# Two norms of x moved to earlier stages and halved by ScalarE, beta, router and weight pieces in other groups

## The chip, the cores and the metric

The kernel runs on one core of a Trainium2 chip. The metric is the time of one execution on the device in microseconds (us), the median of three runs. The engines are PE (TensorE: matmuls), DVE (VectorE), ACT (ScalarE), POOL (GpSimd) and SP (SyncE, which here only issues DMAs). Each runs its own instructions in the order in which they are written; semaphores order the engines among each other.

## The reference

The input x is 16 batches of 256 x 1024 in float32, ctx is 16 x 256 x 512. Two residual steps follow each other, both scaled by the tanh of a gate:

```
x = x + tanh(g_xattn) * attn(layernorm(x), ctx, masks)
x = x + tanh(g_ffn)   * ffn(layernorm(x))

attn(x, y):  q = WS(wq) y + bq;  k = WS(wk) y + bk;  v = WS(wv) x + bv       WS: rows of the weight made mean 0, variance 1
             s = softmax(q k^T / SCALE) for 8 heads of 32 channels, over the channels (32 x 32 scores a head)
             out = WS(wo) (s v) + bo + x;  norm of out over the channels, * gamma + beta, * mask
ffn(x):      p = softmax(x wr^T); the best two of 8 experts, gates = their shares
             h = silu(silu(x w1^T) w3^T) w2^T;  row indices_k gets + gate * h    (rows 0 to 7 alone receive anything)
```

The weights w1, w3 and w2 are 1024 x 1024. Because the gates' indices point at only eight rows, w2 is applied once at the end to eight accumulated rows.

## The kernel before, in words

The 16 batches go in 8 pairs. Every product that needs more than one half's accuracy is made of float16 halves (hi and lo): three matmuls hi*hi, hi*lo, lo*hi in place of one in float32.

**Passes.** After a prologue of some 113 us (the attention of pair 0, the weights' norms and scales) eight passes follow, j = 0 to 7. Pass j runs the feed-forward part of pair j in 16 groups (`group(j, g)`): groups 0 to 7 make 128 rows each of h1 = silu(x w1^T), groups 8 to 15 of silu(h1 w3^T); a group is 24 matmuls of 128x512 on PE (L665), then tanh (ACT, L899), a product (DVE, L1344), the hi half (ACT, L905) and the lo half (DVE, L1349). In the same groups the attention of pair j+1 runs as 15 stages: stage s lies in group s+1 and comes before the group's ffn on ACT and DVE (`attention(ja, g - 1)`), except for what `attention_late` has, which comes behind it. So a stage's work that is late holds up the feed-forward work behind it on the same engine, and the other way round. Pass 7 has no attention. A pass of the steady part (pass k from 1 on) starts at about 264 + 127.5 (k - 1) us. PE mixes the tiny matmuls of attention between the big ones, so that it waits only where a result of another engine is late.

**The stages** (b = 0, 1 are the two batches of the pair, q = 2j + b):

- 0, 2: q and k of b (matmuls L539; DVE `qk_out` L1292; ACT `q_scaled` L842), then scores (PE, L548).
- 1, 3: `softmax` of b on DVE (L1202 to L1218) with the exponential on ACT (L847). 2, 3: POOL `bias_part` (L432), bo times the mask into `ub`.
- 3, 4: `t1_high` on ACT (L858) and `t1_low` on DVE (L1297) split a 128x512 product that PE takes up at L573; `ln1` on DVE: statistics of x (L1176, L1182), then its coefficients on POOL (`coefs`, L369 to L381).
- 4, 5: `normed` on ACT, behind the group's ffn: x times its coefficients, two operations 128x1024 in float32 (L793); `m_high` (L851), `m_low` (L1191), `cb` (L854, from PE L558 on).
- 5, 6: `bias_tiles` on DVE (L1227, eight tiles 128x256), `x_high` on DVE (L1187: the hi half of x, 128x2048), `x_low` on POOL (L396: the lo half).
- 7, 8: PE transposes x (L595) and multiplies it (L599) for 8 token tiles; DVE `attention_out` (L1243, L1247, L1238) empties the banks and takes statistics, four banks in turn; POOL `values` makes the coefficients of the second norm (`coc`), and `add_beta` (L412, L415, two halves an instance, four instances a pair) adds beta times the mask to x.
- 8, 9: ACT `v_normed` (L864), PE transposes (L612) back to x. 9 to 14: the second layernorm, and x leaves for DRAM, from where it comes back transposed as the tokens of the next pass.

**The router.** 64 + 64 matmuls of 16 columns (L674) after group ROUTER[0] on PE, the best two on DVE behind group ROUTER[1] (L1355 to L1370), an exponential on ACT (L910), the gates on DVE ahead of the ffn of group ROUTER[2] (L1375 to L1396). ROUTER is (1, 2, 3); the gates are first used in group 8.

**The weights in pass 0.** w1 and w3 reach PE as 16 blocks of 128 rows in float16 halves, transposed. A block is a piece: `w_high(i)` on ACT (L831, 128x1024), `w_low(i)` on DVE (L1156), then a `turn` on SP (L293), two transposing DMAs hi and lo. The staging area has five slots of 128x1024 hi and lo; `w_slot(i)` gives slot and use, and piece i waits until the piece before it in its slot has been turned. Pieces 0 to 4 are made in the prologue, the others in the groups of pass 0 by `w_blocks(g)`, between the attention part and the group's ffn, on ACT and DVE alike. SP issues in its own order; the x of pair 1 (`load_x(1)`, L261, two loads of 1 MB, after the store of x of pair 0 has left) stands ahead of the turns of blocks 8 to 15.

Where such an order is written out, the key lines are:

```python
            def group(j, g, ja=None, w3=False, jn=None):
                if ja is not None and g > 0:
                    attention(ja, g - 1)
                if w3:
                    for i in w_blocks(g):
                        w_high(i)
```

## Time and profile before

| | us |
|---|---|
| three runs | 1136.23 median (1135.97 to 1136.84) |
| the profiled execution | 1137.7, its span 1135.8, so 1.9 lie around the span |
| busy in the span | PE 1043.5 (92%), DVE 805.0 (71%), ACT 469.9 (41%), POOL 415.6 (37%) |
| mean granted TensorE clock | 0.974 |
| prologue, pass 0, passes 1 to 6, pass 7 | 0 to 113, 113 to about 264, 127.5 each, from 1036 |

The profiled execution is 1.5 us above the median of the runs. The page's busy time of PE counts a stage's matmuls as they overlap; in a steady pass PE stands still for about 3 us of 127.5. The granted clock is 1.00 in the steady passes; it is lower in the first 112 us (0.82) and in parts of pass 0.

### The profile page before, as it was taken

How to read it: one execution, taken by the hardware profiler on the slowest of the kernel's cores; microseconds unless marked ns; L12 is line 12 of the kernel's file. 1: busy time of each engine (PE TensorE's matmuls, PEld its weight loads, DVE VectorE, ACT ScalarE, POOL GpSimd, SP SyncE). 2: the span in 40 equal slices, each digit the busy share in tenths (PEclk: the TensorE clock that was granted, in tenths of full speed). 3: DMA queues.
4: the chain of work that ended last, by engine and by line, in shares of the span. 5: the costliest groups of instructions: out<-in, count | busy, mean ns of one | idle time of the engine just before them, and what ended most of it. 6: DMA issues, size and time to landing. Idle time of an engine off the chain costs nothing.

```text
span 1135.8 us, 17656 instructions
## 1 busy us (share of the span) xinstructions
PE 1043.5 (92%) x6502; PEld 594.8 (52%) x6502; DVE 805.0 (71%) x1915; ACT 469.9 (41%) x714; POOL 415.6 (37%) x498
## 2 busy tenths in 40 slices
PE   4672898999999999999999999999999999999998
PEld 2461454645555455645555455645555455644452
DVE  5987688975798668975798668975798668963221
ACT  4378344263335424263335424263336424262341
POOL 2493015831267014831267014831167015820000
PEclk9786889999999999999999999999999999999999
DMA  8705983153002700153002600162002600063000
GB/s 306 193 20 107 217 205 46 38 147 114 1 20 87 191 0 0 37 149 109 0 18 92 185 0 0 37 157 101 0 18 97 181 0 0 0 166 132 1 1 2
DMA packets 129377, 90.20 MB, mean 79 GB/s; under 512 B 103135, under 2 KB 112933, under 8 KB 129341
## 3 DMA queue, kind: packets, MB, share of 16 engines
q1 hardware_dynamic: 127280, 88.16, 28.1%
q10 hardware_dynamic: 2060, 1.58, 0.5%
q8 instruction: 20, 0.33, 0.1%
q14 instruction: 17, 0.13, 0.0%
HBM read 47.75 MB, written 16.81 MB: 57 GB/s over the span
## 4 chain that ended last, share of the span: by engine, by line
PE 55%; DVE 21%; POOL 9%; ACT 6%; issue 6%; DMA 2%; SPq 1%; POOLq 0%; ACTq 0%; DVEq 0%
PE bank L665 39%; PE bank L539 6%; DVE ub L1227 5%; POOL xbuf L415 3%; POOL mtmp L412 3%; POOL coc L376 2%; DVE ub L1247 2%; PE bank L548 2%; DVE bst L1176 2%; DVE ub L1243 2%; ACT ub L864 2%; PE bank L612 1%; ACT h_hi L905 1%; DVE x_hi L1187 1%; DVE act_t L1344 1%
## 5 line engine op out<-in xcount | busy, mean ns | idle before, releaser
L665 PE MATMUL bank<-xt_hi,w1b 128*128 128x512 f16 x1024 | 326.4, 381 | 1.8 <-DMA xt_lo<-mrow 1.2
L665 PE MATMUL bank<-w3b,h_hi 128*128 128x512 f16 x1024 | 304.5, 379 | 0.0
L665 PE MATMUL bank<-xt_lo,w1b 128*128 128x512 f16 x512 | 194.9, 381 | 0.0
L665 PE MATMUL bank<-w3b,h_lo 128*128 128x512 f16 x512 | 194.0, 379 | 0.0
L899 ACT ACTIVATE act_t<-bank,fs 128x512 f32<-128x512 f32 x128 | 86.9, 679 | 191.3 <-PE bank L665 191.3
L1349 DVE SCALAR_TENSOR_TENSOR h_lo<-act_t,h_hi 128x512 f16<-128x512 f32 x128 | 98.8, 772 | 91.7 <-ACT h_hi L905 91.7
L665 PEld LDWEIGHTS bank<-xt_hi,w1b 128*128 128x128 f16 x1024 | 100.5, 98 | 116.9 <-issue 3.7
L905 ACT ACTIVATE h_hi<-act_t 128x512 f16<-128x512 f32 x128 | 80.8, 631 | 193.8 <-DVE act_t L1344 193.8
L1344 DVE SCALAR_TENSOR_TENSOR act_t<-act_t,bank 128x512 f32<-128x512 f32 x128 | 86.6, 676 | 100.6 <-ACT act_t L899 100.3
L665 PEld LDWEIGHTS bank<-w3b,h_hi 128*128 128x128 f16 x1024 | 98.0, 98 | 76.0
L432 POOL TENSOR_TENSOR ub<-bo_b,mcur 128x512 f32<-128x512 f32 x64 | 65.4, 1051 | 189.7 <-DVE dg L1202 176.9
L369 POOL TENSOR_TENSOR co<-mv,minus 128x2 f32<-128x2 f32 x32 | 10.1, 316 | 227.6 <-DVE mv L1182 146.4
L396 POOL TENSOR_TENSOR x_lo<-xbuf,x_hi 128x512 f16<-128x512 f32 x64 | 80.6, 1290 | 32.1 <-DVE x_hi L1187 27.5
L539 PE MATMUL bank<-wqk_hi,x_hi 128*128 128x512 f16 x256 | 86.7, 384 | 0.5 <-DVE x_hi L1050 0.5
L415 POOL TENSOR_TENSOR xbuf<-xbuf,mtmp 128x512 f32<-128x512 f32 x64 | 81.7, 1276 | 5.0
L665 PEld LDWEIGHTS bank<-w3b,h_lo 128*128 128x128 f16 x512 | 50.0, 98 | 60.5
L864 ACT ACTIVATE ub<-ub,coc 128x256 f32<-128x256 f32 x128 | 64.7, 589 | 38.8 <-POOL coc L381 38.8
L665 PEld LDWEIGHTS bank<-xt_lo,w1b 128*128 128x128 f16 x512 | 50.3, 98 | 55.0 <-issue 0.6
L1292 DVE SCALAR_TENSOR_TENSOR ub<-bank,ysc,qkb_b 128x512 f32<-128x512 f32 x64 | 46.6, 748 | 44.8 <-PE bank L539 44.8
L599 PE MATMUL bank<-m_hi,x_hi 128*128 128x256 f16 x256 | 71.2, 278 | 0.0
L599 PE MATMUL bank<-m_lo,x_hi 128*128 128x256 f16 x256 | 71.0, 277 | 0.0
L599 PE MATMUL bank<-m_hi,x_lo 128*128 128x256 f16 x256 | 70.8, 277 | 0.0
(197 smaller groups left out, 1792.8 us busy)
## 6 DMA issues: line engine op xcount, KB each, us to landing
xbuf<-in_x_dram SPq DMA_DIRECT2D x16, 1024.0 KB, 8.7
out_dram<-xbuf SPq DMA_DIRECT2D x16, 1024.0 KB, 4.4
x_lo<-in_ctx_dram SPq DMA_DIRECT2D x16, 512.0 KB, 3.4
mrow<-in_mask_dram SPq DMA_DIRECT2D x16, 512.0 KB, 4.5
w1b<-in_w_dram SPq DMA_DIRECT2D x8, 512.0 KB, 6.7
w3b<-in_w_dram SPq DMA_DIRECT2D x8, 512.0 KB, 7.8
xbuf<-in_w_dram SPq DMA_DIRECT2D x1, 4096.0 KB, 13.7
xt_hi<-x_hi SPq DMA_TRANSPOSE x32, 3.4
```

The lines of the kernel that those rows point to most:

```text
L396: ins = pool.tensor_tensor(x_lo[:, b, n, at], xs[b][:, n, at], x_hi[:, b, n, at], ALU.subtract)
L415: pool.tensor_tensor(xa[b][:, c, h], xa[b][:, c, h], mtmp[:, :], ALU.add)\
L432: ins = pool.tensor_tensor(u[b][:, tt, :], bo_b[:, :].unsqueeze(1).broadcast_to([P, 2, S]), m1c[:, b, tt].unsqueeze(2).broadcast_to([P, 2, ...
L539: mm = pe.matmul(bk[t][:, :], left[b][:, c, P * t:P * t + P], right[:, c, :], start=n == 0, stop=n == 5)
L599: mm = pe.matmul(bk[:, S:2 * S], left[:, b, c, P * t:P * t + P], right[:, b, c, :], start=n == 0, stop=n == 5)
L665: mm = pe.matmul(bk[:, :], left, right, start=d == 0 and n == 0, stop=d == FT - 1 and n == 2)
L864: act.activation(u[b][:, t, :], u[b][:, t, :], ACT.Identity, bias=coc[:, 3, t:t + 1], scale=coc[:, 2, t:t + 1]).then_inc(sm["v_ready"], 1)
L899: act.activation(act_t[:, g % 2, :], fbk[g % 2][:, :], ACT.Tanh, scale=fs[:, 0:1] if first else fs[:, 1:2]).then_inc(sm["th_ready"], 1)
L905: act.activation(h1_hi[:, g, :] if first else h2_hi[:, g % 3, :], act_t[:, g % 2, :], ACT.Copy, scale=H1S if first else H2S).then_inc(sm[" ...
L1227: ins = dve.scalar_tensor_tensor(out=u[b][:, t, :], in0=cb[:, b, :], scalar=m2c[:, b, t:t + 1], in1=u[b][:, t, :], op0=ALU.mult, op1=ALU.add)
L1344: dve.scalar_tensor_tensor(out=buf, in0=buf, scalar=1.0, in1=fbk[g % 2][:, :], op0=ALU.add, op1=ALU.mult)\
L1349: dve.scalar_tensor_tensor(out=lo, in0=buf, scalar=H1S if first else H2S, in1=hi, op0=ALU.mult, op1=ALU.subtract).then_inc(sm["h_lo"], 1)
```

## The change

It has six parts.

1. **The first norm of x.** `normed` on ACT now writes both x in float32 and its hi half x_hi from the raw x: four operations of 128x1024 in place of two, and DVE's cast `x_high` (in the prologue an ACT copy, L947) is gone, with the semaphore xhi_ready. It stands in the late part of stage 1 (b = 0) and in stage 4 ahead of `t1_high` (b = 1), where it stood in the late parts of stages 4 and 5. DVE's statistics go to stages 1 and 2; on POOL coefficients, `bias_part` and `x_low` are gathered in stages 2 and 3, with waits for `s_ready`.
2. **The halves around the softmax.** In stage 3 DVE runs the first half of the softmax (`below_largest`), `t1_low(2j)` and the second half (`block_weights`); ACT's `t1_high(2j)` stands ahead of `score_exp`. Those of 2j+1 stay in stage 4.
3. **beta.** Three of the four `add_beta` stand in stage 6, behind a wait for the pair's second bias tiles; stage 7 has `values(2j)` first, then the fourth.
4. **The router** goes from groups (1, 2, 3) to (4, 5, 6).
5. **The weights' pieces** stand behind each group's ffn on ACT and DVE; the slots are dealt anew, piece 5 is made in the prologue.
6. **x of pass 1** is issued from ACT's queue behind the ffn of group 0 in place of SP's queue.

```diff
@@ -57,7 +57,7 @@
-ROUTER = (1, 2, 3)
+ROUTER = (4, 5, 6)
@@ -82,12 +82,12 @@
-        return ((3, 0), (4, 0), (0, 0), (1, 0), (2, 0), (0, 1), (1, 1), (2, 1),
-                (0, 2), (1, 2), (2, 2), (0, 3), (1, 3), (2, 3), (0, 4), (0, 5))[i]
+        return ((3, 0), (4, 0), (0, 0), (1, 0), (2, 0), (4, 1), (0, 1), (1, 1),
+                (2, 1), (0, 2), (1, 2), (2, 2), (0, 3), (2, 3), (0, 4), (2, 4))[i]
...
-        return {0: (5, 6, 7), 1: (8, 9), 2: (10, 11), 3: (12, 13), 4: (14,), 6: (15,)}.get(g, ())
+        return {0: (6, 7), 1: (8, 9), 2: (10, 11, 12), 3: (13, 14), 4: (15,)}.get(g, ())
@@ -295,10 +295,11 @@
-                load_x(j)
                 if j == 1:
...
                         turn(i)
+                else:
+                    load_x(j)
                 if not last:
@@ -386,11 +387,11 @@
-            def ln1(q):
-                coefs(q, mv, co, CH, EPS, XS, "ln1", (sm["xs_ready"], q))
+            def ln1(q, b):
+                coefs(q, mv, co[:, b], CH, EPS, XS, "ln1", (sm["xs_ready"], q - 1))
             def x_low(q, b):
-                pool.wait_ge(sm["xhi_ready"], q + 1)
+                pool.wait_ge(sm["xs_ready"], q + 1)
                 for h in range(4):
@@ -436,29 +437,35 @@
                     y_largest(jn)
-                if s in (3, 4):
-                    ln1(2 * j + s - 3)
-                if s in (2, 3):
-                    bias_part(2 * j + s - 2, s - 2)
-                if s in (5, 6):
-                    x_low(2 * j + s - 5, s - 5)
-                if s == 7:
+                if s == 2:
+                    pool.wait_ge(sm["s_ready"], 2 * j + 1)
+                    ln1(2 * j, 0)
+                    bias_part(2 * j, 0)
+                    x_low(2 * j, 0)
+                if s == 3:
+                    ln1(2 * j + 1, 1)
+                    pool.wait_ge(sm["s_ready"], 2 * j + 2)
+                    bias_part(2 * j + 1, 1)
+                    x_low(2 * j + 1, 1)
+                if s == 6:
+                    pool.wait_ge(sm["ub_ready"], 2 * j + 2)
                     add_beta(j, 0, 0)
-                    values(2 * j, 0)
                     add_beta(j, 0, 1)
                     add_beta(j, 1, 0)
+                if s == 7:
+                    values(2 * j, 0)
+                    add_beta(j, 1, 1)
                 if s == 8:
                     values(2 * j + 1, 1)
-                    add_beta(j, 1, 1)
                 if s in (9, 10):
...
             bias_part(0, 0)
-            ln1(0)
+            ln1(0, 0)
             x_low(0, 0)
-            ln1(1)
+            ln1(1, 1)
             add_beta(0, 0, 0)
@@ -655,7 +662,7 @@
                     if g == FT and d == 0 and first_pair(j):
-                        for slot, n in enumerate((6, 4, 4)):
+                        for slot, n in enumerate((5, 3, 5)):
                             pe.wait_ge(w_turned[slot], 32 * n)
@@ -787,12 +794,16 @@
         def _(act):
-            def normed(q, b, c_, s_coef, s_done):
-                act.wait_ge(s_coef, q + 1)
+            def normed(q, b):
+                act.wait_ge(sm["ln1_coef"], q + 1)
+                if isinstance(q, int) and q < 2:
+                    act.wait_ge(sm["qk_mm"], CT * (q + 1))
                 for c in range(CH):
-                    ins = act.activation(xs[b][:, c, :], xa[b][:, c, :], ACT.Identity,
-                                         bias=c_[:, 3, c:c + 1], scale=c_[:, 2, c:c + 1])
-                ins.then_inc(s_done, 1)
+                    for x in (x_hi[:, b], xs[b]):
+                        ins = act.activation(x[:, c, :], xa[b][:, c, :], ACT.Identity, bias=co[:, b, 3, c:c + 1],
+                                             scale=co[:, b, 2, c:c + 1])
+                ins.then_inc(sm["xs_ready"], 1)
@@ -875,12 +886,15 @@
                     q_scaled(2 * j + s // 2, s // 2)
+                if s == 3:
+                    t1_high(2 * j)
                 if s in (1, 3):
...
                     m_high(2 * j + s - 4, s - 4)
-                if s in (3, 4):
-                    t1_high(2 * j + s - 3)
+                if s == 4:
+                    normed(2 * j + 1, 1)
+                    t1_high(2 * j + 1)
                 if s in (8, 9):
@@ -890,8 +904,8 @@
                     y_high(jn, s - 13)
-                if s in (4, 5):
-                    normed(2 * j + s - 4, s - 4, co, sm["ln1_coef"], sm["xs_ready"])
+                if s == 1:
+                    normed(2 * j, 0)
@@ -913,18 +927,28 @@
                 if w3:
-                    for i in w_blocks(g):
-                        w_high(i)
                     if g in (0, 2, 4, 6, FT):
                         n = (0, 2, 4, 6, FT).index(g)
-                        act.wait_ge(w_turned[(3, 4, 1, 2, 0)[n]], (32, 32, 128, 128, 192)[n])
+                        act.wait_ge(w_turned[(3, 4, 1, 2, 0)[n]], (32, 64, 96, 160, 160)[n])
                     if g == FT:
...
                 ffn(j, g)
+                if w3:
+                    if g == 0:
+                        load_next_x()
+                    for i in w_blocks(g):
+                        w_high(i)
                 if ja is not None:
...
                     gates(j)
+            def load_next_x():
+                for b in range(2):
+                    act.wait_ge(out_done[b], 16)
+                    act.wait_ge(sm["xs2_ready"], CH * (1 + b))
+                    act.dma_start(xa[b], xd[2 + b]).then_inc(x_in[b], 16)
@@ -939,12 +963,6 @@
                                    accum_out=wsum[:, k, f:f + 1]).then_inc(sm["w_rows"], 1)
-            def x_high(b):
-                act.wait_ge(sm["qk_mm"], CT * (b + 1))
-                act.wait_ge(sm["xs_ready"], b + 1)
-                act.activation(x_hi[:, b], xs[b], ACT.Copy).then_inc(sm["xhi_ready"], 1)
@@ -966,13 +984,11 @@
             small_high()
-            normed(0, 0, co, sm["ln1_coef"], sm["xs_ready"])
-            x_high(0)
+            normed(0, 0)
             m_high(0, 0)
             score_exp(1)
-            normed(1, 1, co, sm["ln1_coef"], sm["xs_ready"])
             t1_high(1, bk=rbk)
-            x_high(1)
+            normed(1, 1)
             row_sums(0, range(0, 3))
@@ -989,6 +1005,7 @@
             y_high(1, 1)
+            w_high(5)
             act.wait_ge(sm["fs_set"], 1)
@@ -1181,10 +1198,6 @@
                 ins.then_inc(sm["ln1_mv"], 1)
-            def x_high(q, b):
-                dve.wait_ge(sm["xs_ready"], q + 1)
-                dve.tensor_copy(x_hi[:, b], xs[b]).then_inc(sm["xhi_ready"], 1)
@@ -1308,16 +1321,20 @@
                         qk_out(2 * j + s // 2, s // 2, t)
-                if s in (1, 3):
-                    softmax(2 * j + s // 2, s // 2)
+                if s == 1:
+                    softmax(2 * j, 0)
+                if s == 3:
+                    below_largest(2 * j + 1, 1)
+                    t1_low(2 * j)
+                    block_weights(2 * j + 1, 1)
+                if s in (1, 2):
+                    ln1(j, s - 1)
                 if s == 4:
                     m_low(2 * j, 0)
-                if s in (3, 4):
-                    t1_low(2 * j + s - 3)
-                    ln1(j, s - 3)
+                if s == 4:
+                    t1_low(2 * j + 1)
                 if s in (5, 6):
                     bias_tiles(2 * j + s - 5, s - 5)
-                    x_high(2 * j + s - 5, s - 5)
                 if s == 5:
@@ -1401,10 +1418,10 @@
                     gates(j)
+                ffn(j, g)
                 if w3:
...
                         w_low(i)
-                ffn(j, g)
                 if g == 1 and not first_pair(j):
@@ -1497,6 +1514,7 @@
                 y_low(1, b)
+            w_low(5)
             for g in range(GROUPS):
```

ScalarE in groups 0 and 1 of pass 0, before (L831 weights' hi half, L899 and L905 ffn, L842 q_scaled):

```order
L831 ACTIVATE h_hi<-w1b,sc 128x1024 x3
L899 ACTIVATE act_t<-bank,fs 128x512
L905 ACTIVATE h_hi<-act_t 128x512
L842 ACTIVATE ub<-ub,mcur 128x256 x4
L831 ACTIVATE h_hi<-w3b,sc 128x1024 x2
L899 ACTIVATE act_t<-bank,fs 128x512
L905 ACTIVATE h_hi<-act_t 128x512
L847 ACTIVATE dg<-dg 128x64
L831 ACTIVATE h_hi<-w3b,sc 128x1024 x2
L899 ACTIVATE act_t<-bank,fs 128x512
L905 ACTIVATE h_hi<-act_t 128x512
```

and now (L842 weights, L913 and L919 ffn, L951 the load of x, L853 q_scaled):

```order
L842 ACTIVATE h_hi<-w1b,sc 128x1024 x2
L847 ACTIVATE x_hi<-x_lo,ysc 128x1024 x2
L842 ACTIVATE h_hi<-w1b,sc 128x1024
L913 ACTIVATE act_t<-bank,fs 128x512
L919 ACTIVATE h_hi<-act_t 128x512
L951 DMA xbuf<-in_x_dram 128x2x1024 x2
L842 ACTIVATE h_hi<-w1b,sc 128x1024 x2
L853 ACTIVATE ub<-ub,mcur 128x256 x4
```

The ffn of a group is ahead of the pieces, only two pieces are left in group 0, and the loads of x are issued there. Then, in groups 1 to 3 of the changed kernel (L858 score_exp, L804 the norm of x):

```order
L842 ACTIVATE h_hi<-w3b,sc 128x1024 x2
L858 ACTIVATE dg<-dg 128x64
L913 ACTIVATE act_t<-bank,fs 128x512
L919 ACTIVATE h_hi<-act_t 128x512
L842 ACTIVATE h_hi<-w3b,sc 128x1024 x3
L804 ACTIVATE x_hi<-xbuf,co 128x1024
L804 ACTIVATE xbuf<-xbuf,co 128x1024
L804 ACTIVATE x_hi<-xbuf,co 128x1024
L804 ACTIVATE xbuf<-xbuf,co 128x1024
L853 ACTIVATE ub<-ub,mcur 128x256 x4
L913 ACTIVATE act_t<-bank,fs 128x512
L919 ACTIVATE h_hi<-act_t 128x512
```

The four operations of the norm stand between three pieces of weights and the scaling of the second batch's q (L853). GpSimd from stage 3 to stage 7 of a pass, before (L369 to L381 coefficients, L432 bias_part, L396 x_low, L412 and L415 beta, L369 with coc: `values`):

```order
L432 TENSOR_TENSOR ub<-bo_b,mcur 128x512 x4
L369 TENSOR_TENSOR co<-mv,minus 128x2
L370 TENSOR_SCALAR co<-mv 128x2
L374 TENSOR_TENSOR co<-co,nhalf 128x2
L381 TENSOR_TENSOR co<-co 128x2
L396 TENSOR_TENSOR x_lo<-xbuf,x_hi 128x512 x8
L412 TENSOR_TENSOR mtmp<-mrow,gcol 128x512
L415 TENSOR_TENSOR xbuf<-xbuf,mtmp 128x512
L412 TENSOR_TENSOR mtmp<-mrow,gcol 128x512
L415 TENSOR_TENSOR xbuf<-xbuf,mtmp 128x512
L369 TENSOR_TENSOR coc<-mvc,minus 128x8
```

and now from stage 2 on, where L370 to L382 are the coefficients, L433 bias_part and L397 x_low:

```order
L370 TENSOR_TENSOR co<-mv,minus 128x2
L371 TENSOR_SCALAR co<-mv 128x2
L375 TENSOR_TENSOR co<-co,nhalf 128x2
L382 TENSOR_TENSOR co<-co 128x2
L433 TENSOR_TENSOR ub<-bo_b,mcur 128x512 x4
L397 TENSOR_TENSOR x_lo<-xbuf,x_hi 128x512 x4
L370 TENSOR_TENSOR co<-mv,minus 128x2
L371 TENSOR_SCALAR co<-mv 128x2
L375 TENSOR_TENSOR co<-co,nhalf 128x2
L382 TENSOR_TENSOR co<-co 128x2
L433 TENSOR_TENSOR ub<-bo_b,mcur 128x512 x4
L397 TENSOR_TENSOR x_lo<-xbuf,x_hi 128x512 x4
```

Behind these rows the changed kernel has six pairs of beta (L413, L416) and only then the coefficients coc; before, two such pairs stand ahead of coc.

## Rows read from the trace of the kernel before

**Rows 1.** Waits of PE, pass 402.5 to 530: line waited for; us, times, longest.

```profile
PE bank L595 <- DVE ub L1247: 1.2, 1, 1.2
PE bank L612 <- ACT ub L864: 1.1, 1, 1.1
PE bank L595 <- POOL x_lo L396: 0.8, 1, 0.8
```

**Rows 2.** Windows of one pass and of 140 to 144 us; columns of the page, PEclk clock.

```profile
402.50:530.00 127.50, 124.25 (x803) 71.14 (x800) 96.10 (x230) 51.96 (x79) 51.29 (x60) 1.00 0.22 66
...
140.00:144.00 4.00, 3.74 (x17) 3.66 (x18) 2.72 (x3) 2.86 (x4) 0.00 (x0) 0.50 0.95 255
```

**Rows 3.** Waits of PE over the whole span.

```profile
PE bank L612 <- ACT ub L864: 14.0, 9, 5.6
PE bank L595 <- DVE ub L1247: 9.3, 8, 1.6
...
PE bank L595 <- POOL x_lo L396: 6.7, 7, 1.6
```

**Rows 4.** Lines by form, ScalarE: the norm of x.

```profile
L793 ACT ACTIVATE xbuf<-xbuf,co 128x1024 f32<-128x1024 f32 x32 | 37.8, 1228 | 5.3 <-POOL co L381 5.3
```

**Rows 5.** Timeline of ScalarE: start, us, line, operation, [idle before <-releaser].

```profile
129.57 1.15 ACT L831 ACTIVATE h_hi<-w1b,sc 128x1024 f16<-128x1024 f32 x1 [1.55 <-DMA w1b<-h_lo]
132.34 1.15 ACT L831 ACTIVATE h_hi<-w1b,sc 128x1024 f16<-128x1024 f32 x1 [1.62 <-DMA w1b<-h_lo]
...
421.79 0.51 ACT L842 ACTIVATE ub<-ub,mcur 128x256 f32<-128x256 f32 x1 [1.44 <-DVE ub L1292]
```

**Rows 6.** Timeline of PE, places where it waited, and the second scores.

```profile
140.26 3.78 PE L548 MATMUL bank<-ub 128*128 128x128 f32 x16 [3.32 <-ACT ub L842]
...
162.55 3.53 PE L548 MATMUL bank<-ub 128*128 128x128 f32 x16 [2.04 <-ACT ub L842]
...
422.74 1.95 PE L548 MATMUL bank<-ub 128*128 128x128 f32 x16
...
458.42 0.44 PE L595 MATMUL bank<-ident,xbuf 128*128 128x128 f32 x2 [1.24 <-DVE ub L1247]
...
485.12 0.65 PE L612 MATMUL bank<-ident,ub 128*128 128x128 f32 x4 [1.12 <-ACT ub L864]
```

**Rows 7.** Timeline of SyncE's queue, turns of weights at 142 and 150 us.

```profile
142.59 4.44 SPq L293 DMA_TRANSPOSE w3b<-h_hi  x1
...
150.88 1.31 SPq L293 DMA_TRANSPOSE w3b<-h_hi  x1
```

**Rows 8.** Waits of PE from 112 to 200 us.

```profile
PE bank L558 <- ACT cb L854: 1.3, 1, 1.3
...
PE bank L573 <- DVE t_lo L1297: 0.9, 1, 0.9
```

**Rows 9.** Timeline of VectorE, one pass.

```profile
414.80 0.22 DVE L1355 COPY lg<-bank 128x64 f32<-128x64 f32 x1
...
416.44 0.17 DVE L1370 CAST topf<-topi 128x8 f32<-128x8 uint32 x1
...
441.03 3.25 DVE L1227 SCALAR_TENSOR_TENSOR ub<-cb,mcur,ub 128x256 f32<-128x256 f32 x8
...
448.43 5.04 DVE L1227 SCALAR_TENSOR_TENSOR ub<-cb,mcur,ub 128x256 f32<-128x256 f32 x8
453.39 1.22 DVE L1187 CAST x_hi<-xbuf 128x2048 f16<-128x2048 f32 x1
...
457.88 0.48 DVE L1247 SCALAR_TENSOR_TENSOR ub<-bank,mcur,ub 128x256 f32<-128x256 f32 x1
...
478.02 0.54 DVE L1256 BATCH_NORM_AGGREGATE mvc<-bst 128x2 f32<-128x6 f32 x7
```

**Rows 10.** Timeline of GpSimd, the same pass.

```profile
454.69 4.95 POOL L396 TENSOR_TENSOR x_lo<-xbuf,x_hi 128x512 f16<-128x512 f32 x4 [3.87 <-DVE x_hi L1187]
...
478.37 1.27 POOL L415 TENSOR_TENSOR xbuf<-xbuf,mtmp 128x512 f32<-128x512 f32 x1
```

4 lines of the change are left out of this document (2 added, 2 removed).

## The prediction

> **What bounds the kernel now.** I read the waits of PE for one steady pass first. PE stands still three times in 127.5 us, for 3.1 us in all: 1.2 for VectorE's `attention_out` (a bank that is not yet emptied), 1.1 for ScalarE's v, 0.8 for GpSimd's x_lo [rows 1]. The window of the same pass has PE busy 124.25 of 127.50 at a granted clock of 1.00 [rows 2]. So PE bounds the steady passes, and no edit that leaves its matmuls alone can give more than those 3.1 us a pass. Over the whole span the three waits are 9.3 us (8 times), 14.0 (9 times, of which two in the prologue, 5.6 the longest) and 6.7 (7 times) [rows 3]. What is left is the prologue and pass 0, where PE waited 3.32 and 2.04 us for the scaled q of the two batches [rows 6] and 1.3 and 0.9 us at two smaller places [rows 8].
>
> **The norm of x in two outputs.** 32 operations of 128x1024 take 37.8 us [rows 4], 1.18 each in pairs; I take the fp16 output at the same price, and a norm is then four, 4.6 us of ScalarE, in place of two, 2.36, and VectorE's cast of 1.22 [rows 9]. ScalarE gets 2 x 2.3 us a pass more, and has room: it is busy 51.96 of 127.50 [rows 2]. What matters is the place. GpSimd waits for x_hi before it makes x_lo (idle 3.87 us, then 4.95 us [rows 10]), and its x_lo of b = 0 is what PE waits for. Now x_hi is there some 20 us earlier, so that this wait goes in all seven passes: **+6.7**. Bounds: 0 (if x_lo, now behind `bias_part`, were as late as before) and 6.7.
>
> In stage 1 the block of 4.6 us stands in front of `q_scaled` of the second batch. The last of its four scalings starts at 421.79 and takes 0.51, the scores start at 422.74 [rows 5, 6], so 0.44 us are spare; three of the four are made earlier than needed, so about 1.1 us in all. The statistics of x (2.7 us on VectorE) are now in stage 1 behind the softmax, and I put the end of the block at about 0.4 us before that limit. Some passes may miss it: I take 0.3 us a pass, **-2.1**; bounds 0 and -1.7 a pass, which is what a lateness of 2.8 us would leave.
>
> **VectorE around stages 5 to 8.** In the order of the engine, between `ffn` of group 5 and `attention_out`, the two casts go (2 x 1.22), the bias tiles of the second batch no longer run beside x_lo (5.04 against 3.25 us for the same eight tiles [rows 9]: -1.8) and the lo half of group 6 neither (about -0.5). The router comes: its best two take 1.8 us (414.80 to 416.61 [rows 9]), its gates about as much, 1.7. Three pairs of beta now start right behind the second bias tiles and run beside the lo half of group 7 as x_lo did before. Against that the statistics are no longer in front. The sum is 4.7 + 0.5 - 3.5, but the chain also waits for ScalarE's tanh and hi half in between, which swallows most; `attention_out` begins 0.4 to 0.5 us earlier relative to PE. The wait of 1.24 us at 458.42 [rows 6] becomes 0.8. Six passes by 0.45 and pass 0 by 0.8: **+3.5**. Bounds: +9.3 (wait gone, [rows 3]) and -7 (1 us a pass later, when beta slows both VectorE operations of group 7 by the 1.8 us of the bias tiles). [...]
>
> **v.** `values` starts when GpSimd has finished a beta at 478.37 + 1.27 = 479.64 [rows 10], VectorE's aggregates ended at 478.02 + 0.54 = 478.56 [rows 9]. Now no beta is in front of that `values`: it begins 1.0 us earlier, and so do the v operations and PE's transposes, which waited 1.12 us at 485.12 [rows 6]. Seven passes: **+7.0**. Bounds: 0 (the four betas come earlier but last longer and are still running) and +7.5 (the 14.0 of [rows 3] without the prologue's 6.5).
>
> **The halves around the softmax** go within the softmax of stage 3: PE takes t_lo up at nearly the same time; 0 in the steady passes, with 0.2 to 0.9 us spare. The other one of stage 4 stands behind a block of 4.6 us; bounds 0 and -1.
>
> **Prologue.** ScalarE's block of 4.6 us stands for 2.36 and a copy of 1.9; of the 0.3 an instance I count 0.2, **-0.4**.
>
> **Pass 0, first scores.** ScalarE was held by pieces that wait for the slots' DMAs (idle 1.55 and 1.62 us at 129.57 and 132.34 [rows 5]) and group 0's ffn was behind the last one. Now one piece fewer is in the group and the ffn is in front: the last lo half ends at about 132, four `qk_out` of 0.68 end at 134.8, q is scaled at 135.3. PE arrived at 140.26 - 3.32 = 136.94 [rows 6]; without the router (64 + 64 matmuls, 1.6 us) and a wait of 0.6, it arrives at 134.7. The scores start at 135.3: 5.0 earlier, of which 1.6 is router work still to be done: +3.4. [...] Together +4.5.
>
> **Pass 0, second scores.** Here the work that was moved comes back. The load of x stood before the turns 8 to 15; a turn's DMA took 4.44 us of the queue beside it and 1.31 alone [rows 7]. The load now starts near 128 us, beside the turns 5 to 7 that the pieces of groups 0 and 1 wait for. If these are delayed as turn 8 was, by about 5.5 us, piece 9 is ready at 145.9 in place of 143.8, the softmax follows till 149, the statistics till 151.9, the ffn of group 2 till 153.2, three pieces of 1.05 till 156.3, the norm till 160.9, the scaled q at 162.6. PE arrives at about 152.6 and waits ten us. Before, the second scores started at 162.55 [rows 6]: the 4.5 are swallowed, and the router is still owed: -1.6 against before at this place. Each estimate in this chain can slip; I take one us more, -2.6. The two small waits behind (1.3 and 0.9 [rows 8]) go: +2.2. Sum of pass 0: **-0.4**; bounds +6 (the turns are not delayed: -2.6 becomes +2.9) and -8 (each of three pieces waits for its turn once more, 2.7 us apiece).
>
> [...]
>
> **Sum.** 6.7 - 2.1 + 3.5 + 7.0 - 0.4 - 0.4 = 14.3. The profiled execution took 1137.7 us: 1123.4. It is 1.5 above the median of the runs; against the median the forecast is 1121.9 us.
>
> **The rivals.**
> *A, the second norm's block makes PE wait at group 8 (slower).* In stage 4 the norm stands in front of `t1_high` and of the ffn of group 5, then VectorE has the best two, bias tiles, m_low and gates before the product of group 6, whose bank PE needs at the start of group 8 (about 450). By the durations above VectorE has that product 0.5 to 2 us early. If coefficients come late behind x_lo of the first batch, or both bias tiles run beside x_lo (1.8 each), it is late by 3.5 less 0.5 = 3.0 us a pass, 21 in all, while 6.7 + 7.0 remain gained: 1136.2 - 13.7 + 21 + 0.8 = 1144.3. It decides from 2 us a pass. For it: ScalarE's block is the largest piece of work ever put there. Against it: the statistics have left stage 4, and x_lo of b = 1 ends before the tiles. Chance 0.06.
> *B, weights.* The slots wait for their turns in pass 0 and pieces pile up in front of the norm: -8 in place of -0.4, 1129.5. For it: PE's ten us of standing still also lower the clock behind. Chance 0.13.
> *C, the load does not disturb the turns.* +5.5 in pass 0: 1116.4. For it: at 128 us the queues are at 1.3 us a DMA with the store gone. Against: the 4.44. Chance 0.19.
> *D, VectorE and v stay as late as before:* router and beta take back what the casts gave, and only x_lo's wait goes: 14.3 - 3.5 - 7.0 = 3.8 or, with the spare 2.1 not spent, 5.9: about 1131. Chance 0.12.
> *The forecast* has 0.50. Its own range is 1118 to 1126.
>
> **How the numbers follow.** A difference under 0.2% (2.3 us) can't be told from none here. Faster by more than that are the forecast, B, C and most of D: 0.91. Same: the slow end of D 0.03 and the fast end of A 0.01. Slower: the rest of A, 0.05. For 8 in 10, A and the slow side of D are left out above, the fastest end of C below: 1112 to 1130.
>
> **What would show it.** No wait for x_lo at L595 in the list of PE's waits; the wait for v under 0.3 us a pass; that for `attention_out` 0.8; a steady pass of 125.5 us. In pass 0 the first scores at 135 to 136 and the second at 162 to 164, behind a wait of about ten us with the release by ScalarE's q; turns 5 to 7 with 4 us a DMA. The prediction is wrong if a steady pass is over 126.5, if a new wait (z of group 6, t_lo, q) stands in every pass, or if pass 0 moves by more than 6 us.

## The result, and the profile after

The changed kernel takes 1156.49 us in the median (1154.58 to 1156.80, four runs), before 1136.42 (1135.97 to 1136.84). The ratio is 1.0172, with a 95% interval of 1.0159 to 1.0184: 1.7% slower, where 1121.9 us were predicted. The profiled execution took 1154.58 us, its span 1152.8.

The waits of PE over the span, to be laid beside [rows 3], with the same columns (line waited for; us, times, longest). L602 is `attention_out`'s bank as L595 was, L619 is v as L612 was, and L555 is q as L548 was. The first line is that of L548 before the change, the others are from the changed kernel:

```profile
PE bank L548 <- ACT ub L842: 8.0, 4, 3.3
```

```profile
PE bank L555 <- ACT ub L853: 39.8, 9, 7.9
...
PE bank L619 <- ACT ub L875: 6.5, 2, 5.6
...
PE bank L602 <- DVE ub L1260: 4.6, 8, 1.5
```

The three waits on which the gain rested did what was forecast: that for x_lo is gone, that for v is down to the two in the prologue (6.5), that for `attention_out` is halved. In their place PE waits 39.8 us for the scaled q (L555) where it waited 8.0. Of these, 5.5 to 5.9 us stand at the second scores of each of passes 1 to 5 (28.2 in all), and 7.9 at those of pass 0:

```profile
294.10 2.29 PE L555 MATMUL bank<-ub 128*128 128x128 f32 x9 [5.75 <-ACT ub L853]
```

The wait costs more than itself. These are windows of pass 2, in which the second scores start at 426.93 (columns of [rows 2]; the PEclk column stands behind POOL's):

```profile
424.00:426.00 2.00, 0.00 (x0) 0.00 (x0) 0.00 (x0) 2.00 (x5) 1.24 (x2) 1.00 0.00 0
426.00:428.00 2.00, 1.07 (x5) 1.07 (x6) 0.52 (x1) 1.45 (x4) 2.00 (x3) 0.50 0.00 0
...
430.00:432.00 2.00, 2.00 (x8) 1.05 (x7) 1.54 (x7) 0.00 (x0) 1.53 (x4) 0.50 0.00 0
432.00:434.00 2.00, 2.00 (x8) 1.21 (x7) 0.18 (x1) 0.00 (x0) 0.00 (x0) 0.79 0.00 0
434.00:436.00 2.00, 2.00 (x11) 0.91 (x10) 1.27 (x5) 0.74 (x2) 0.00 (x0) 1.00 0.00 0
```

After PE had stood still from 421.2 to 426.9 the granted clock was 0.50 for some six us of work, until about 432.8; that is 2.9 us more. Passes 1, 4 and 5 lose 2.4 to 2.8 us in the same way, pass 3 some 1.4 (worked out from how long each still works at 0.50). A pass takes 132.3 us on average ((823.44 - 294.10) / 4 from one second scores to the next) where it took 127.5. Pass 6, whose attention is outside the loop, has no such wait, and 125.2 us lie between its `attention_out` and that of the pass before.

What is late shows on ScalarE, VectorE and GpSimd around that place. First ScalarE (start, us, operation, idle time before it and its releaser):

```profile
412.56 0.63 ACT L919 ACTIVATE h_hi<-act_t 128x512 f16<-128x512 f32 x1 [2.28 <-DVE act_t L1361]
420.65 1.24 ACT L804 ACTIVATE x_hi<-xbuf,co 128x1024 f16<-128x1024 f32 x1 [7.46 <-POOL co L382]
...
424.06 1.23 ACT L804 ACTIVATE xbuf<-xbuf,co 128x1024 f32<-128x1024 f32 x1
425.19 1.69 ACT L853 ACTIVATE ub<-ub,mcur 128x256 f32<-128x256 f32 x4
```

The norm of x is four operations, one started every 1.13 us, 4.6 us in all, as worked out, and the four scalings follow at once. But it begins at 420.65, after 7.46 us of waiting for GpSimd's coefficients. VectorE had the statistics long before:

```profile
408.08 0.91 DVE L1231 TENSOR_TENSOR sblk<-dg,dr 32x64 f32<-32x64 f32 x4
409.02 2.47 DVE L1193 BATCH_NORM_STATS2 bst<-xbuf 128x6 f32<-128x512 f32 x4
...
411.66 0.15 DVE L1199 BATCH_NORM_AGGREGATE mv<-bst 128x2 f32<-128x12 f32 x1
```

The aggregates end at 411.66 + 0.15 = 411.81, `s_ready` came at 408.99, and GpSimd starts on the coefficients only at 419.06, 7.25 us later:

```profile
378.08 1.10 POOL L387 TENSOR_TENSOR pspare<-minus 128x1 f32<-128x1 f32 x1 [8.62 <-DVE ms L1034]
385.33 0.37 POOL L388 PARTITION_ALL_REDUCE ms<-ms  x1 [6.15 <-issue]
419.06 0.19 POOL L370 TENSOR_TENSOR co<-mv,minus 128x2 f32<-128x2 f32 x1 [33.36 <-issue]
```

The trace puts 33.36 us of GpSimd's idle time down to "issue", that is, to nothing that it shows. In the five passes that have the wait, the coefficients start 7.0 to 7.4 us behind the aggregates. The two rows above point to the place: between a plain operation (L387) and the partition_all_reduce (L388) lie 6.15 us, also "issue". The kernel before has the same there, and yet its next plain operation is on time:

```profile
378.32 1.11 POOL L386 TENSOR_TENSOR pspare<-minus 128x1 f32<-128x1 f32 x1 [8.63 <-DVE ms L1017]
385.52 0.37 POOL L387 PARTITION_ALL_REDUCE ms<-ms  x1 [6.10 <-issue]
408.42 1.04 POOL L432 TENSOR_TENSOR ub<-bo_b,mcur 128x512 f32<-128x512 f32 x1 [22.52 <-DVE dg L1202]
```

It starts 0.10 us behind the end of the copies that it waits for (407.40 + 0.92). I took the 6.15 us and the 7.25 us for a reload of GpSimd's code, one on the way to the all-reduce and one on the way back, ahead of the next plain operation. That is my assumption: no trace shows what GpSimd does there. "Reload" and "way back" are used below for the idle time alone. In the two kernels GpSimd has this ahead of the loop's first plain operation:

```
before:   bias_part: wait sm_copy;  wait bias_set
after:    wait s_ready;  ln1: wait ln1_mv;  wait xs_ready (q - 1)
```

`q - 1` is a semaphore's value less one, for which a register is computed. My theory was that with it the way back stands behind these waits. Then it no longer falls into GpSimd's idle time behind the all-reduce, but begins when the statistics are there. In pass 6, behind the loop, the coefficients come 0.15 us behind the aggregates (941.17 and 941.02). The experiments test the theory.

### The profile page after: what moved, and what is told of

Its sections match the earlier page's. It is cut to its first block, busy times and chain, and to the rows that moved or that the text cites. A ratio compares the mean times of both kernels' runs of the same rounds, so it can differ in the third digit from the quotient of the medians.

```text
span 1152.8 us, 17676 instructions
## 1 busy us (share of the span) xinstructions
PE 1048.6 (91%) x6502; PEld 602.0 (52%) x6502; DVE 775.1 (67%) x1901; ACT 499.8 (43%) x744; POOL 404.1 (35%) x498
## 4 chain that ended last, share of the span: by engine, by line
PE 65%; DVE 16%; ACT 7%; issue 6%; POOL 3%; DMA 1%; SPq 1%; ACTq 0%; DVEq 0%; POOLq 0%
PE bank L672 43%; PE bank L606 5%; DVE ub L1240 4%; PE bank L546 4%; PE bank L555 2%; PE bank L619 2%; PE bank L602 2%; DVE act_t L1361 2%; ACT h_hi L919 1%; DVE bst L1193 1%; PE bank L729 1%; ACT xbuf L804 1%; PE bank L681 1%; PE bank L565 1%; PE bank L696 1%
## 5 line engine op out<-in xcount | busy, mean ns | idle before, releaser
L919 ACT ACTIVATE h_hi<-act_t 128x512 f16<-128x512 f32 x128 | 80.6, 630 | 193.7 <-DVE act_t L1361 193.7
L1366 DVE SCALAR_TENSOR_TENSOR h_lo<-act_t,h_hi 128x512 f16<-128x512 f32 x128 | 102.3, 799 | 91.5 <-ACT h_hi L919 91.5
L913 ACT ACTIVATE act_t<-bank,fs 128x512 f32<-128x512 f32 x128 | 86.7, 678 | 157.9 <-PE bank L672 157.8
L370 POOL TENSOR_TENSOR co<-mv,minus 128x2 f32<-128x2 f32 x32 | 10.2, 320 | 327.4 <-issue 193.6
L413 POOL TENSOR_TENSOR mtmp<-mrow,gcol 128x512 f32<-128x512 f32 x64 | 69.1, 1080 | 90.0 <-DVE ub L1240 85.7
L397 POOL TENSOR_TENSOR x_lo<-xbuf,x_hi 128x512 f16<-128x512 f32 x64 | 75.1, 1205 | 37.3 <-ACT xbuf L804 37.3
L433 POOL TENSOR_TENSOR ub<-bo_b,mcur 128x512 f32<-128x512 f32 x64 | 71.9, 1153 | 44.7 <-DVE sblk L1231 31.6
L416 POOL TENSOR_TENSOR xbuf<-xbuf,mtmp 128x512 f32<-128x512 f32 x64 | 84.2, 1316 | 5.0
L1305 DVE SCALAR_TENSOR_TENSOR ub<-bank,ysc,qkb_b 128x512 f32<-128x512 f32 x64 | 47.2, 748 | 51.3 <-PE bank L546 51.2
L555 PE MATMUL bank<-ub 128*128 128x128 f32 x256 | 43.5, 341 | 39.8 <-ACT ub L853 39.8
```

The lines of the kernel that those rows point to most:

```text
L397: ins = pool.tensor_tensor(x_lo[:, b, n, at], xs[b][:, n, at], x_hi[:, b, n, at], ALU.subtract)
L413: pool.tensor_tensor(mtmp[:, :], mrow[:, b, h], gcol[:, 1, c:c + 1].broadcast_to([P, TC]), ALU.mult)\
L416: pool.tensor_tensor(xa[b][:, c, h], xa[b][:, c, h], mtmp[:, :], ALU.add)\
L433: ins = pool.tensor_tensor(u[b][:, tt, :], bo_b[:, :].unsqueeze(1).broadcast_to([P, 2, S]), m1c[:, b, tt].unsqueeze(2).broadcast_to([P, 2, ...
L555: mm = pe.matmul(bk[:, P * g:P * g + P], qk[b][:, t, P * g:P * g + P], qk[b][:, t, S + P * g:S + P * g + P], start=t == 0, stop=t == CT - 1)
L913: act.activation(act_t[:, g % 2, :], fbk[g % 2][:, :], ACT.Tanh, scale=fs[:, 0:1] if first else fs[:, 1:2]).then_inc(sm["th_ready"], 1)
```

## The experiments

"Early reload" below is the kernel of e1; the later kernels build on it. The times of before, taken beside them, were 1136.1 to 1136.3.

**e1: early reload.** One small operation of GpSimd per pair at stage 0, with a tile of its own, so that by the theory the way back stands ahead of it and not behind the waits for the statistics:

```diff
             def attention(j, s, jn=None):
+                if s == 0:
+                    pool.tensor_tensor(pwarm[:, :], minus[:, 0:1], minus[:, 0:1], ALU.mult)
                 if s == 12 and jn is not None:
                     y_largest(jn)
```

> The changed kernel with one GpSimd operation of one column at stage 0 of each pair, ahead of all waits of the pass. [...] With the small operation in front it runs while GpSimd is idle; the coefficients start at once after the statistics (about 411.9 in the pass that now has them at 419.1), the wait for the second scores (5.7 us and the lower clock behind) goes in the five passes that have it, a pass falls from 132.8 to 125.3 us, and the time to 1156.5 - 5 x 7.4 = 1119.5 (1118 to 1122). Rival (the block): ScalarE's 4.6 us of norm ahead of the second q is itself too long, or the wait for s_ready holds GpSimd; then nothing changes, 1156.

Measured: 1114.21 us (1113.50 to 1114.83), ratio to before 0.9808 (0.9792 to 0.9824), 42.3 us below the changed kernel and 3.8 below the lowest that I had expected. GpSimd:

```profile
377.11 0.37 POOL L389 PARTITION_ALL_REDUCE ms<-ms  x1 [6.04 <-issue]
388.16 0.18 POOL L440 TENSOR_TENSOR pwarm<-minus 128x1 f32<-128x1 f32 x1 [10.68 <-issue]
403.92 0.19 POOL L371 TENSOR_TENSOR co<-mv,minus 128x2 f32<-128x2 f32 x1 [15.58 <-DVE mv L1202]
```

The small operation has the idle "issue" time in front of it now, 10.68 us up to 388.16, and the coefficients start 0.23 us after the aggregates (403.54 + 0.15). ScalarE's block and PE's second scores:

```profile
405.89 1.24 ACT L807 ACTIVATE x_hi<-xbuf,co 128x1024 f16<-128x1024 f32 x1 [0.81 <-POOL co L383]
...
409.31 1.23 ACT L807 ACTIVATE xbuf<-xbuf,co 128x1024 f32<-128x1024 f32 x1
...
411.99 0.51 ACT L856 ACTIVATE ub<-ub,mcur 128x256 f32<-128x256 f32 x1 [0.25 <-DVE ub L1308]
```

```profile
412.94 1.95 PE L558 MATMUL bank<-ub 128*128 128x128 f32 x16
```

The last q is scaled at 411.99 + 0.51 = 412.50 and the scores start at 412.94, without a wait: the same 0.44 us to spare as in [rows 5, 6]. PE waits for q in none of passes 1 to 6, so the block of 4.6 us was not too long for its place. PE's waits from 112 to 1090 us, and one pass (from the `attention_out` at 323.98 to the next, 124.14 us, clock 1.00):

```profile
PE bank L558 <- ACT ub L856: 9.0, 2, 8.0
PE bank L605 <- DVE ub L1263: 4.3, 7, 1.5
```

```profile
323.98:448.12 124.14, 123.66 (x797) 71.24 (x797) 89.91 (x228) 56.30 (x83) 49.53 (x62) 1.00 0.25 68
```

A pass falls from 132.34 to 124.13 us on average, 8.2 where I had expected 7.4 to 7.5. The wait was 5.65 of it on average and the lower clock 2.6.

**e2: the changed kernel without the waits for s_ready.**

```diff
-                    pool.wait_ge(sm["s_ready"], 2 * j + 1)
...
-                    pool.wait_ge(sm["s_ready"], 2 * j + 2)
```

> The changed kernel without GpSimd's two waits for s_ready in stages 2 and 3. Theory (code reload): the reload stands behind the wait for the statistics of x all the same, and that one ends last; 1156 to 1157, the wait at the second scores still 5.5 to 5.8 us. Rival (the wait for s_ready holds GpSimd): the coefficients come 5 to 7 us earlier and the time falls to 1120 to 1130.

Measured: 1159.28 us (1157.54 to 1163.0), ratio 1.0199 (1.0182 to 1.0216); GpSimd's "issue" of 33.47 us and waits for q of 41.1 us in all, up to 9.2. The wait for s_ready did not hold GpSimd. The kernel is 2.8 us slower than the changed one and 2.3 above what I had expected. In its trace, which is of the slowest of the four executions (1163.0), pass 0 has the difference: PE waits 1.3 us more at the second scores, 1.2 for `cb` and 0.8 more for `attention_out`.

**e3: the kernel before with a late reload.** Two waits more at stage 2, one of them for a computed value, so that these waits stand ahead of GpSimd's first plain operation as in the changed kernel:

```diff
             def attention(j, s, jn=None):
+                if s == 2:
+                    pool.wait_ge(sm["sm_copy"], 2 * j + 1)
+                    pool.wait_ge(sm["xs_ready"], 2 * j - 1)
```

> The kernel before with two waits more at GpSimd's stage 2, built so that the reload of code comes behind the wait for the first scores' copy (sm_copy), ahead of bias_part. Theory: bias_part of b = 0 starts about 7 us later (415.6 in place of 408.4 in the pass from 402.5) in the passes of the loop, and the time stays 1136.4 within 1 us, since its tiles are first needed at 441. Rival (the reload costs its 7 us wherever it stands in the pass): 1136.4 + 5 x 7 = 1171.

Measured: 1136.26 us (1135.78 to 1136.7), ratio 1.0000 (0.9991 to 1.0010).

```profile
384.31 0.37 POOL L387 PARTITION_ALL_REDUCE ms<-ms  x1 [5.96 <-issue]
414.62 4.03 POOL L432 TENSOR_TENSOR ub<-bo_b,mcur 128x512 f32<-128x512 f32 x4 [29.93 <-issue]
```

The copy that it waits for ended at 407.27, `bias_part` began at 414.62: 7.35 us later, under the same "issue". Here the 7.35 us cost the kernel nothing, as expected, since the bias tiles are needed 25 us later. The cost is that of the place.

**e4: early reload, no waits for s_ready.** Both edits.

> Both edits: the small GpSimd operation at stage 0 and no waits for s_ready. Theory: as with the early reload alone, 1118 to 1122; x_lo and bias_part of b = 1 may then run beside the softmax of stage 3 and slow it (2.45 in place of 0.91 us for the last step), at most +1.5 us a pass if t_lo or the second softmax is late, so 1119 to 1130. Rival (the wait for s_ready is half of the cause): clearly faster than the early reload alone.

Measured: 1121.35 us (1120.44 to 1121.68), ratio 0.9869 (0.9852 to 0.9885). The waits for s_ready are worth 7.1 us: without them PE waits 1.03 us for `attention_out` in a pass in place of 0.46, and a pass takes 124.74 in place of 124.13. That is 3.0 us in five passes. Of the rest, 1.9 are in pass 0 and 2.3 in pass 6 and behind it, where PE waits 2.1 us for `attention_out` in place of 1.5 and the clock falls to 0.50 for a short while (952.7 to 956.1 us).

**e5: early reload, ROUTER = (1, 2, 3).**

```diff
-ROUTER = (4, 5, 6)
+ROUTER = (1, 2, 3)
```

> The kernel with the early reload (1114.2 us, passes of 124.1) and ROUTER = (1, 2, 3) again. Theory (the router's 3.5 us of VectorE are what is left of the wait of 0.46 us for attention_out): that wait goes in six passes, -2.8, but the best two now stand behind the ffn of group 2, ahead of the second q's evacuation; the norm of x ends about 1 us before the scaled q is needed, so 0 to +1 us a pass there, and in pass 0 the first scores start 1.6 later for PE's router work. Sum 1112 to 1120, 1115 the likeliest. Rival (the router's move is worth more, since VectorE holds up t_lo or the softmax of stage 3): 1120 to 1130, with a new wait of 1 us or more a pass for q or t_lo.

Measured: 1119.91 us (1119.12 to 1120.28), ratio 0.9856 (0.9841 to 0.9871), so the move of the router is worth 5.7 us, at the edge of what I expected. In a pass the wait for `attention_out` is gone, but there is one for t_lo, which was the rival's sign:

```profile
PE bank L583 <- DVE t_lo L1313: 1.0, 1, 1.0
```

The gates stand behind the statistics and ahead of the ffn of group 3, and t_lo behind that. A pass takes 124.5 us; the larger part of the 5.7 is in pass 0, where the wait at the second scores is 10.8 us.

**e6: early reload, x of pass 1 issued by SyncE ahead of turn 8**, as before the change (`load_x(j)` at the head of `pair`, `load_next_x` not called).

> The kernel with the early reload and the x of pass 1 issued by SyncE's queue ahead of the turns of blocks 8 to 15, as before the change. Theory (the load slows whatever turn stands beside it, by the 16 DMA engines that all queues share): the turn at 130 takes 1.3 us a DMA in place of 4.53 and 2.29, so turn 6 lands about 4.4 us earlier and w_high(9) with it; but the load, issued behind turn 7, then slows turn 8 and the wait for slot 1's and 2's turns in group 2. The second scores of pass 0 start 2 to 4 us earlier, 1110 to 1113; none if turn 8 passes the delay on, 1114. Rival (the ACT queue spares the turns): later second scores, 1117 to 1120.

Measured: 1113.15 us (1112.45 to 1114.97), ratio 0.9798 (0.9784 to 0.9811); the fastest kernel of the study, though its interval overlaps that of e1. First SyncE's queue in the changed kernel, where the loads were issued by ScalarE at 127.89, then in e6, where they were issued by SyncE at 138.83:

```profile
128.40 1.59 SPq L293 DMA_TRANSPOSE w1b<-h_lo  x1
130.03 4.53 SPq L293 DMA_TRANSPOSE w1b<-h_hi  x1
```

```profile
129.40 1.34 SPq L294 DMA_TRANSPOSE w1b<-h_hi  x1
130.78 1.33 SPq L294 DMA_TRANSPOSE w1b<-h_lo  x1
...
139.77 5.23 SPq L294 DMA_TRANSPOSE w3b<-h_hi  x1
145.06 4.64 SPq L294 DMA_TRANSPOSE w3b<-h_lo  x1
```

The same DMA of the same turn takes 4.53 us of the queue beside a load that another engine issued, and 1.34 without it. In the changed kernel ScalarE's queue took 95.6% of the 16 DMA engines' time from 130.0 to 134.6 us and SyncE's 5.8%; from 134.6 to 137.0 it was 47.2% and 67.3%, together 101% and 115% by this count. Moved back, the load stands beside turn 8 (5.23 and 4.64 us). Turn 8 is slow without it too, though less: in the changed kernel its second DMA still takes 4.50 us at 144.81, behind the loads of the masks at 142.42. So not all of the 4.44 of [rows 7] was the load of x. The second scores start at 161.59, after a wait of 8.9, against 162.03 after 8.0. Counted from the start of pass 0, both lie 48 us behind it: turn 8 passes the delay on. The edit moves the load in time as well as to another queue, and the two together make no difference to the kernel's time that these runs can tell.

**e7: early reload, add_beta in stages 7 and 8 as before**, and no wait in stage 6:

```diff
-                if s == 6:
-                    pool.wait_ge(sm["ub_ready"], 2 * j + 2)
-                    add_beta(j, 0, 0)
...
+                if s == 7:
+                    add_beta(j, 0, 0)
+                    values(2 * j, 0)
...
```

> The kernel with the early reload and add_beta in stages 7 and 8 as before the change. Theory (the beta in front of `values` was the whole wait for v): the wait for v at the transposes comes back with about 1.0 to 1.1 us in each of seven passes, the wait of 0.46 for attention_out goes in six: 1114.2 + 7.4 - 2.8 = 1118.8 (1117 to 1121). Rival (v comes in time thanks to VectorE's earlier work, beta is neutral): 1111 to 1114, no wait for v.

Measured: 1143.01 us (1141.85 to 1146.07), ratio 1.0062 (1.0048 to 1.0076), 28.8 us slower than e1 and outside both expectations.

```profile
PE bank L603 <- DVE ub L1261: 14.0, 7, 2.0
...
PE bank L673 <- DVE act_t L1362: 7.0, 7, 1.0
PE bank L620 <- ACT ub L876: 3.7, 6, 1.1
```

A wait of 1.0 us a pass for the product of group 6 (L673, its bank) and 2.0 for `attention_out` appear. Behind the 2.0 the granted clock also falls in four of the passes, as at 332.0 to 335.5 with 0.55 on average; a pass takes 128.1 to 128.8 us where e1 has 124.1. GpSimd, early with x_lo since the change, goes straight on to beta at 442.55, and VectorE's bias tiles of b = 0 run beside it:

```profile
444.87 5.03 DVE L1241 SCALAR_TENSOR_TENSOR ub<-cb,mcur,ub 128x256 f32<-128x256 f32 x8
```

5.03 us for the eight tiles, as in [rows 9] beside x_lo, where e1 has 3.26. What I had taken for one edit was two: the place of beta, and the wait that keeps it off the bias tiles. e11 parts them.

**e8: early reload, the pieces ahead of each group's ffn** on ACT and DVE, with the new slots and blocks.

> The kernel with the early reload and the pieces of weights ahead of each group's ffn in pass 0, with the new slots and blocks. Theory: group 0's ffn waits for two pieces, w_low(7) ends at about the same 132.5 as now, and the first scores start 1 to 3 us later; in group 2 three pieces stand ahead of the ffn and the norm behind it, the norm no earlier. 1114.2 + 1 to + 5, so 1115 to 1119. Rival (the order of pieces and ffn decides the second scores, since the product of group 2 is made earlier than needed): the norm and the second scores no later, 1112 to 1115.

Measured: 1119.26 us (1116.27 to 1119.62), ratio 0.9848 (0.9834 to 0.9861). The order of pieces and ffn is worth about 5 us by the medians. The trace is that of the fastest of the five executions (1116.27 us). In it pass 0 takes 3.2 us more up to its `attention_out`. The second scores wait 5.1 us in place of 8.0, but group 2 waits 2.5 us for the product of its bank, the first scores 2.0 in place of 1.0, and `attention_out` 1.3 in place of 0.5.

**e9: early reload, two pieces fewer in group 2.**

```diff
-        return {0: (6, 7), 1: (8, 9), 2: (10, 11, 12), 3: (13, 14), 4: (15,)}.get(g, ())
+        return {0: (6, 7), 1: (8, 9), 2: (10,), 3: (11, 12, 13), 4: (14, 15)}.get(g, ())
```

> The kernel with the early reload and the blocks {0: (6, 7), 1: (8, 9), 2: (10,), 3: (11, 12, 13), 4: (14, 15)}. Theory (in pass 0 the norm of x waits behind three pieces of group 2): with one piece there ScalarE's norm starts about 2.5 us earlier and so do the second scores (159.5 in place of 162.0), and their wait falls from 8.0 to 5.5; later groups have spare time for the pieces: 1114.2 - 2.5 = 1111.7 (1110.5 to 1113). Rival (the pieces taken out of group 2 make the next wait, before the second softmax or at group 6 or 8): 1114 to 1117.

Measured: 1117.99 us (1115.8 to 1118.91), ratio 0.9839 (0.9826 to 0.9853). The second scores came 4.1 us earlier, and the rival's mechanism was right nonetheless (its range ended at 1117):

```profile
157.89 3.78 PE L558 MATMUL bank<-ub 128*128 128x128 f32 x16 [4.89 <-ACT ub L856]
...
171.84 0.28 PE L583 MATMUL bank<-t_hi,wv_hi 128*128 128x256 f16 x1 [3.46 <-DVE t_lo L1313]
```

t_lo now stands behind pieces of group 3, of which one waits 5.09 us on ScalarE for its slot's turn, and PE waits 3.46 us for t_lo: the 3.1 us of waiting gained at the scores are lost at the next place.

**e10: the blocks of e9 with the load of e6.**

> The same blocks with the x of pass 1 in SyncE's queue ahead of turn 8. Theory: the two add only in part, since turn 8 beside the load holds slot 1 and so piece 10 or 11; 1110 to 1113. Rival (the load by SyncE's queue costs what the blocks gave): 1113 to 1115.

Measured: 1115.98 us (1115.49 to 1116.73), ratio 0.9823 (0.9809 to 0.9836); above both ranges. With this load the blocks of e9 cost 2.8 us against e6; the wait of 3.42 us for t_lo is here as in e9.

**e11: as e7, with the wait for the second bias tiles at the head of stage 7.**

```diff
                 if s == 7:
+                    pool.wait_ge(sm["ub_ready"], 2 * j + 2)
                     add_beta(j, 0, 0)
                     values(2 * j, 0)
```

> The kernel with the early reload and add_beta in stages 7 and 8 as before the change, but stage 7 begins with the wait for the second bias tiles (ub_ready) that the changed kernel has in stage 6. Theory (in e7 it was the missing wait, beta beside the bias tiles, that made the waits for z of group 6 and for attention_out; beta in front of `values` costs only v): those two waits are as with the early reload (0 and 0.46), the wait for v comes back with 1.0 to 1.1 a pass: 1114.2 + 7.5 = 1121.7 (1120 to 1124). Rival (the place of beta itself costs): 1135 to 1143 again.

Measured: 1122.51 us (1122.09 to 1123.75), ratio 0.9879 (0.9864 to 0.9894).

```profile
PE bank L621 <- ACT ub L877: 7.4, 7, 1.1
PE bank L604 <- DVE ub L1262: 4.9, 7, 1.5
```

As expected, the wait for v is back with 1.1 us in each of seven passes (7.4), `attention_out` waits 0.47 in a steady pass as in e1, and the kernel is 8.3 us slower than e1. So beta's place is worth 8.3 us, and the wait that keeps it off the bias tiles another 20.5 (1143.0 - 1122.5).

**e12: the small operation directly behind the all-reduce** in stage 12, none at stage 0.

```diff
                 if s == 12 and jn is not None:
                     y_largest(jn)
+                    pool.tensor_tensor(pwarm[:, :], minus[:, 0:1], minus[:, 0:1], ALU.mult)
```

> The changed kernel with the one-column GpSimd operation directly behind the partition_all_reduce of stage 12, in place of stage 0: the program then has the way back to the plain code there, and none at the loop's start. Theory (the reload hurts only where it stands behind a late wait): as with the early reload, 1114.2 (1112.5 to 1116), coefficients 0.4 us behind the statistics in every pass. Rival (the loop's first wait on a register's value or its jump costs the 7 us, not the code): 1150 to 1157.

Measured: 1115.83 us (1113.05 to 1116.55), ratio 0.9816 (0.9803 to 0.9830).

```profile
387.30 0.18 POOL L441 TENSOR_TENSOR pwarm<-minus 128x1 f32<-128x1 f32 x1 [10.74 <-issue]
403.10 0.20 POOL L371 TENSOR_TENSOR co<-mv,minus 128x2 f32<-128x2 f32 x1 [15.61 <-DVE mv L1201]
```

The time is as expected, and the coefficients follow the aggregates by 0.22 us. The loop still begins with the wait on a register's value, and jumps as before; only the first plain operation behind the all-reduce stands elsewhere. Neither the wait nor the jump costs the seven us.

## Why the prediction was wrong, point by point

**The step that failed** is the one on the block of 4.6 us in stage 1: "I put the end of the block at about 0.4 us before that limit. Some passes may miss it: I take 0.3 us a pass". The size of the block was right: with the coefficients on time it ends 0.44 us before the limit, and costs 0 in passes 1 to 6 (e1). What it left out is what releases it. The coefficients were taken to follow the statistics at once, because GpSimd was idle. GpSimd was idle, but its first plain operation behind the all-reduce came 7.25 us behind the statistics all the same. The term is then 5.65 us of wait and 2.6 of lower clock a pass, five times; by the medians 42.3 us (1156.5 - 1114.2) in place of 2.1. The range's low side for it, 1.7 us a pass, was made from a lateness of 2.8 us that no row gave, and no lower clock behind a wait was counted in it.

That GpSimd needs time around the all-reduce could have been read from the trace before: 5.8 to 6.6 us of "issue" ahead of each all-reduce (6.10 in the row above), which I had passed over since nothing waited there. On the way back the traces show more, 7.25 and 7.35 (after, e3). Before, nothing showed the way back: 22.5 us lay between the all-reduce and `bias_part`, which came 0.10 us behind its copies. That the time goes into a reload of code stays my assumption; the runs show its length, and by e1, e3 and e12 its place.

**The other terms**, by the kernel with the early reload:

| term | predicted | measured | from |
|---|---|---|---|
| x_lo's wait | +6.7 | +6.7 | the wait is in no pass, 6.7 before |
| q behind the norm | -2.1 | 0 with the early reload, -42.3 with the late one | e1 |
| attention_out | +3.5 | +4.6 | 9.3 before, 4.7 in e1; 0.46 in a pass in place of 1.24 |
| v | +7.0 | +7.5; the step back costs 8.3 | e1, e11 |
| prologue | -0.4 | -0.6 | first matmul of pass 0 at 114.09, 113.48 before (113.98 in the changed kernel) |
| pass 0 | -0.4 | +1.4; +2.0 in the changed kernel | below |

In pass 0 of the changed kernel the first scores started at 135.99 (135.3 predicted). The second:

```profile
161.44 3.78 PE L555 MATMUL bank<-ub 128*128 128x128 f32 x16 [7.87 <-ACT ub L853]
```

162.6 was worked out and a us added; it was 161.44, after a wait of 7.9 (10 predicted). The chain of turn, piece, softmax, statistics, ffn, three pieces, norm came as written, the norm starting at 154.92 (156.3 predicted). One turn was slowed, by 4.2 us (4.53 and 2.29 for its two DMAs), where 5.5 had been taken. Of the 4.5 us for the first scores, 1.1 were put down to the granted clock, a term that no run shows. Before, the clock was 0.50 from 140 to 144 us [rows 2] and 0.55 from 144 to 146, which is some 2.7 us of loss by my estimate; in the changed kernel it stayed at 1.00 from 136 to 150, so all of it came back. But behind the second scores it was 0.50 until about 166, some 2.5 us of loss where before the change it was 1.6, and the sum had nothing for that. From the prologue's end to the `attention_out` of pass 0, 90.01 us before (113.48 to 203.49) were 85.81 in e1 (114.09 to 199.90); of these 4.2 the waits for x_lo and `attention_out` are 1.64 and 1.14, so 1.4 are pass 0's own; in the changed kernel itself (113.98 to 199.30) 2.0.

A pass fell by 3.34 us (127.48 to 124.14), of which the three waits as listed explain 0.84 + 0.78 + 1.12 = 2.74. The rest is waiting too. The trace counts a wait from the end that it gives the matmul before, which is 0.38 us behind that one's start, while in a run of such matmuls the next starts after 0.22. So a wait is listed some 0.15 us short, and those below that are not listed at all. Counted from start to start, between the same matmuls of a pass (458.42 to 585.89 before, 448.12 to 572.25 in e1), the gain is 1.01 at x_lo, 0.78 at `attention_out`, 1.25 at v, and 0.26 at the matmuls of L558 in stage 4, where nothing is listed. These 0.6 us a pass are part of why the whole gain with the early reload, 21.9 us, exceeds the sum without the 2.1, which is 16.4; the better pass 0 is another. So the rest of the sum was not right to the us either.

The sum on VectorE, "4.7 + 0.5 - 3.5", has an unexplained 0.5: the two casts, the bias tiles and the lo half of group 6 already make 4.7. Nothing rests on it, since the 0.45 us a pass was then estimated apart from it. It came out as 0.78.

**The rivals.** A (VectorE late at group 8) was not the cause of the loss, but its place was real: its "product of group 6, whose bank PE needs at the start of group 8" is the wait of 1.0 us of e7, and it was the wait for ub_ready, to which I gave no term, that kept the kernel of e1 from it. C (the load leaves the turns alone) was wrong: 4.53 us for a DMA beside it. B and D were wrong. That GpSimd itself would be late was no rival at all. The slower side got 0.05, on one mechanism; there was a second one, which the "issue" on GpSimd ahead of each all-reduce pointed to. That x_lo and v came out at their terms is no luck: each term was a wait that the trace listed, and the wait went. At `attention_out` the direction was right, and the size a pass was short by 0.3 us.
